# First attention of a two-layer transformer kernel: when the small steps of TensorE are put between the units

**Profile.** One profiled execution on the slowest core, in us unless ns is written; L12 is line 12 of the kernel. 1 busy time (PEld: TensorE's weight loads), 2 busy tenths in 40 slices (PEclk: granted clock), 3 DMA queues, 4 the chain that ended last, 5 costly groups with the idle time before them and its releaser, 6 DMA issues.

```text
span 530.2 us, 11554 instructions
## 1 busy us (share of the span) xinstructions
PE 483.2 (91%) x4423; PEld 189.1 (36%) x4423; DVE 387.8 (73%) x1072; ACT 422.9 (80%) x488; POOL 315.5 (60%) x365
## 2 busy tenths in 40 slices
PE   9789999989999999899999988998898889889895
PEld 7522233323333233233322333333333333334344
DVE  3557787887768878877787686868686868676676
ACT  3389998989989889898898887878687867767852
POOL 5654565785666747856574476767675757363311
PEclk9899999999999999999999999999899999999999
DMA  6832032230231312403301111121212121210000
GB/s 254 251 115 74 30 125 46 81 108 14 101 100 52 123 26 85 117 1 120 80 34 39 21 62 32 61 52 62 51 61 52 61 52 61 53 42 22 11 21 23
DMA packets 62778, 36.81 MB, mean 69 GB/s; under 512 B 33120, under 2 KB 59904, under 8 KB 62592
## 3 DMA queue, kind: packets, MB, share of 16 engines
q1 hardware_dynamic: 61328, 34.98, 21.7%
q10 hardware_dynamic: 1392, 1.05, 0.6%
HBM read 9.40 MB, written 5.64 MB: 28 GB/s over the span
## 4 chain that ended last, share of the span: by engine, by line
PE 46%; DVE 15%; POOL 10%; ACT 10%; SPq 7%; DMA 7%; issue 4%; ACTq 1%; DVEq 0%; POOLq 0%
PE o_bank L1012 18%; ACT probs L806 9%; POOL post_normed L545 5%; PE scores L952 4%; PE scores L955 4%; DMA pre_xt<-turned_dram 4%; PE aux_bank L896 3%; PE aux_bank L917 3%; DVE scores L1127 3%; SPq L611 2%; SPq L617 2%; SPq L586 2%; DMA keys_dram<-key_parts 2%; PE aux_bank L925 2%; PE aux_bank L922 2%
## 5 line engine op out<-in xcount | busy, mean ns | idle before, releaser
L806 ACT ACTIVATE probs<-scores 128x1024 f32<-128x1024 f32 (+1 forms) x448 | 404.6, 967 | 83.5 <-DVE scores L1127 67.1
L1127 DVE TENSOR_TENSOR scores<-scores,pack_fold 128x256 f32<-128x256 f32 x256 | 106.2, 426 | 54.9 <-PE scores L955 52.8
L1012 PE MATMUL o_bank<-probs,v_heads 128*32 128x512 f32 x1024 | 136.4, 604 | 4.3 <-DVE o_blocks L1214 4.3
L1012 PE MATMUL o_bank<-probs,v_shared 128*32 128x512 f32 (+3 forms) x1024 | 89.5, 445 | 0.0
L955 PE MATMUL scores<-stack 32*128 32x256 f16 (+3 forms) x512 | 66.4, 298 | 3.2 <-DMA stack<-parts 2.7
L968 PE MATMUL scores<-stack 32*128 32x256 f16 (+3 forms) x512 | 44.9, 305 | 13.4 <-ACT probs L806 12.3
L1127 DVE TENSOR_TENSOR scores<-scores,pack_rest 128x256 f32<-128x256 f32 x128 | 50.5, 422 | 9.0 <-PE scores L968 8.1
L952 PEld LDWEIGHTS scores<-stack 32*128 32x128 f16 x384 | 16.4, 91 | 103.4 <-ACT probs L806 91.4
L689 POOL TENSOR_TENSOR residual<-gated,residual 128x512 f32<-128x512 f32 x15 | 19.3, 1287 | 55.7 <-DVE gated L1266 55.7
L952 PE MATMUL scores<-stack 32*128 32x256 f16 (+2 forms) x384 | 47.8, 278 | 3.1 <-ACT probs L806 2.8
L545 POOL TENSOR_SCALAR pre_normed<-residual,pre_moments,pre_rstd 128x128 f32<-128x128 f32 x60 | 48.1, 812 | 2.6 <-POOL pre_rstd L670 2.5
(11 more groups left out here) (163 smaller groups left out, 661.0 us busy)
## 6 DMA issues: line engine op xcount, KB each, us to landing
stack<-parts SPq DMA_DIRECT2D x154, 128.0 KB, 2.1
turned_dram<-blocks_turned SPq DMA_DIRECT2D x13, 256.0 KB, 2.2
pre_xt<-turned_dram SPq DMA_DIRECT2D x52, 64.0 KB, 2.6
pack_rest<-pack_rest_dram SPq DMA_DIRECT2D x1, 1821.0 KB, 10.1
out_dram<-residual SPq DMA_DIRECT2D x7, 256.0 KB, 2.3
stack<-keys_dram SPq DMA_DIRECT2D x32, 32.0 KB
stack<-parts ACTq DMA_DIRECT2D x6, 128.0 KB, 2.6
pack_fold<-pack_fold_dram SPq DMA_DIRECT2D x1, 576.0 KB, 6.0
```

Of the source, the lines that this page charges most:

```text
L806: act.activation(dst, src, ACT.Exp, scale=scale / (LIFT * LIFT)).then_inc(exp_done, 1)
L1012: last = pe.matmul(o_bank[32 * j:32 * j + 32, q0:S], v, probs[:, g % 4, j, col:col + S - q0], start=first, stop=final and kt == 3)
L1127: dve.tensor_tensor(blocks, blocks, table_ap(table, 2), op).then_inc(diag_done, 1)
```

**Timings so far.**

| what | value |
|---|---|
| time, median of 3 runs | 528.54 us (528.4 to 530.48) |
| profiled execution | 531.96 us, span 530.2 us |
| PE (TensorE matmul) busy | 483.2 us, 91% |
| ACT (ScalarE) busy | 422.9 us, 80%; exponentials 404.6 us, mean 967 ns |
| DVE (VectorE) busy | 387.8 us, 73% |
| POOL (GpSimd) busy | 315.5 us, 60% |
| chain that ended last | PE 46%, DVE 15%, POOL 10%, ACT 10% of the span |

**Computes.**

```python
x = x + attn_a(layernorm(x))   # 16 heads of 8, decay by distance, softmax over 512 keys
x = x + ffn(layernorm(x))
x = x + attn_b(layernorm(x))   # rotated, causal, one key/value head shared
x = x + ffn(layernorm(x))      # x is (8, 512, 128)

def attn_a(x):
    q, k, v = x @ Wq, x @ Wk, x @ Wv
    latent = (k + v) @ W_down_kv
    k, v = latent @ W_up_k, latent @ W_up_v
    scores = einsum('bhqd,bhkd->bhqk', heads(q), heads(k)) * scale * decay
    out = einsum('bhqk,bhkd->bhqd', softmax(scores), heads(v))
    return merge(out) @ Wo

def ffn(x):
    x_prev = shift(x, 1)                       # one position back
    r = sigmoid((mu_r * x + (1 - mu_r) * x_prev) @ W_r.T)
    k = (mu_k * x + (1 - mu_k) * x_prev) @ W_k.T
    return r * (square(relu(k)) @ W_v.T)
```

**Change tried.** In the jobs of kind A the auxiliary steps stand in the even units, with norms alone in unit 1. The last step of the feed-forward (`ffn_v`, its gate on VectorE and the addition on GpSimd) is done at the start of the next job, as `late_ffn_v`; for job 7 that is the first job of kind B. The steps of VectorE move with them. In units 2 and 10 TensorE does no products; the products due there, the first of each half, are done in unit 3 or 11, ahead of that unit's own.

```diff
@@ -98,12 +98,10 @@
     if n == 0:
         return [(u, name, BOTH) for u, name in ((2, "pre_xt"), (3, "q"), (4, "k"), (7, "norms"), (9, "v"))]
     if kind_of(n) == "A":
-        steps = [(0, "pre_xt", BOTH)] if n == 1 else []
-        steps += whole(1, "q")
-        steps += [(4, "wo", BOTH)] + (whole(5, "v") + whole(7, "k") if nxt == "A" else whole(5, "kv"))
-        return steps + [(9, "norms", BOTH),
-                        (10, "post_xt", BOTH), *whole(12, "ffn_k"), (14, "ffn_r", BOTH), (15, "ffn_v", BOTH)]
-    steps = []
+        steps = whole(0, "pre_xt" if n == 1 else "late_ffn_v") + whole(1, "norms") + whole(2, "q") + whole(4, "wo")
+        steps += whole(6, "v") + whole(8, "k") if nxt == "A" else whole(6, "kv")
+        return steps + whole(10, "post_xt") + whole(12, "ffn_k") + whole(14, "ffn_r")
+    steps = whole(0, "late_ffn_v") if n == B else []
     if nxt:
         steps += [(1, "q", BOTH)]
     steps += [(3, "wo", BOTH)]
@@ -272,6 +270,8 @@
             return banks[name][h][:, 0:HALF]
 
         def copied(n, name):
+            if name == "ffn_v" and kind_of(n) == "A":
+                return AUX_AT[n + 1, "late_ffn_v"] + 1
             return AUX_AT[n, name] + 1
 
         def act_empties(n, name):
@@ -734,6 +734,8 @@
 
             for n in range(JOBS):
                 nxt = next_kind(n)
+                if 1 < n <= B:
+                    add_gated(n - 1)
                 if n and n + 2 < JOBS:
                     next_inputs(n)
                 if nxt == "A":
@@ -761,7 +763,7 @@
                     square(n + 1)
                 if n == 0:
                     next_inputs(n)
-                if n:
+                if n >= B:
                     add_gated(n)
             for h in range(2):
                 tiles = slice(2 * h, 2 * h + 2)
@@ -885,6 +887,8 @@
                         pe.wait_ge(mixed_r, n)
                     elif name == "ffn_v":
                         pe.wait_ge(k_acted, n)
+                    elif name == "late_ffn_v":
+                        pe.wait_ge(k_acted, n - 1)
                 if name == "pre_xt":
                     for t, c in tiles:
                         last = pe.transpose(aux[:, c], ln["pre"]["normed"][:, t, :], ident)
@@ -920,7 +924,7 @@
                 elif name == "ffn_r":
                     for t, c in tiles:
                         last = pe.matmul(aux[:, c], mix_r[:, c], w["w_r"], start=True, stop=True)
-                elif name == "ffn_v":
+                elif name in ("ffn_v", "late_ffn_v"):
                     for t, c in tiles:
                         last = pe.matmul(aux[:, c], act_k[:, c], w_v_half[:], start=True, stop=True)
                 if 1 in halves:
@@ -1053,11 +1057,15 @@
                     steps = [(name, halves) for at, name, halves in aux_steps(n) if at == u]
                     if kind_of(n) == "A":
 
+
+                        late, caught_up = u % 8 == 2, u % 8 == 3
                         scores_a(n, u, 0)
-                        if steps:
+                        if caught_up:
+                            behind(g - 1)
+                        elif steps and not late:
                             behind(g)
                         scores_a(n, u, 1)
-                        if not steps:
+                        if caught_up or not (steps or late):
                             behind(g)
                     else:
                         scores_b(n, u)
@@ -1316,44 +1324,46 @@
                     diagonal(n, u, 0)
                     if u == 0:
                         pre_sums(n, range(2))
-                    if u == 1:
-                        pre_sums(n, range(2, TILES))
-                        ln_variance("pre", n + 3)
+                    if u == 1 and n > 1:
+                        gate_ffn(n - 1)
                     if u == 2:
-                        scale_o(n - 1, 1)
+                        read_norms(n)
                     if u == 3:
+                        turn_o(n - 1)
+                    if u == 4:
                         fold(QP, n, "q") if nxt == "A" else swap_q(n)
                     if u == 5:
                         post_sums(n, range(2))
                     if u == 6:
                         ln_variance("post", n)
                     if u == 9 and nxt == "A":
-                        fold(KM, n, "k")
+                        fold(KP, n, "k")
                     if u == 10:
-                        read_norms(n)
+                        take_o(n, 0)
                     if u == 11:
                         scale_o(n, 0)
                     diagonal(n, u, 1)
-                    if u == 0 and n == 1:
-                        copy_turned(n, "pre")
-                    if u == 7:
-                        turn_pre(n)
+                    if u == 0:
+                        if n == 1:
+                            copy_turned(n, "pre")
+                        pre_sums(n, range(2, TILES))
+                        ln_variance("pre", n + 3)
                     if u == 1:
                         take_o(n - 1, 1)
                     if u == 2:
+                        scale_o(n - 1, 1)
+                    if u == 3:
                         fold(QM, n, "q") if nxt == "A" else rope_cos(n)
-                    if u == 3:
-                        turn_o(n - 1)
                     if u == 4:
                         add_attention(n)
                     if u == 5:
                         post_sums(n, range(2, TILES))
                     if u == 6:
+                        turn_pre(n)
+                    if u == 7:
                         place_v(n) if nxt == "A" else rope_key(n)
-                    if u == 8:
-                        fold(KP, n, "k") if nxt == "A" else place_v(n)
                     if u == 9:
-                        take_o(n, 0)
+                        fold(KM, n, "k") if nxt == "A" else place_v(n)
                     if u == 10:
                         copy_turned(n, "post")
                     if u == 11:
@@ -1366,13 +1376,13 @@
                         mix(n, 1)
                     if u == 13:
                         relu(n)
-                    if u == 15:
-                        gate_ffn(n)
 
             def job_b(n):
                 nxt, pre, final = next_kind(n), n + 2 < JOBS, n == JOBS - 1
                 for u in range(UNITS["B"]):
                     diagonal(n, u, 0)
+                    if u == 1 and n == B:
+                        gate_ffn(n - 1)
                     if u == 0 and pre:
                         pre_sums(n)
                     if u == 2:
```

**Predicted.** TensorE was taken to set the pace where steps crowd, ScalarE where there are none. At most 2.0 us a job saved, less 0.8 to 1.0 us of new waits, left about 7 us over seven jobs: 521.5 us, range 515.5 to 528.

**After the run.** The edit cost 4.2% of the run time.

The kernel after takes 550.88 us (median of 4 runs, 549.6 to 554.01), the kernel before beside it 528.47 us. The ratio is 1.042, with a 95% interval of 1.037 to 1.048: 22 us slower, where 7 us faster was forecast.

The account below looks back on a forecast made before the run.

Parts of the forecast that it names:

- most of the 0.8 us wait: Ahead of ffn_k in each job: post_xt before the products gives about 1 us more, removing most of the mix_k wait.
- the change removes no step and only idle time can go: Jobs 1 to 7 of the first attention: nine steps stay in each job; at most 2.0 us of idle time goes.
- the 1.09 us that the prediction gave: TensorE in a job of the first attention: the time the prediction set for one step.
- 0.8 to 1.0 us for q: Start of each job: new waits, q behind norms in the single bank and steps in units 0 and 1, give this back.
- the 0.6 us wait for o_bank: Ahead of a half's first products, TensorE waits for VectorE to empty o_bank; putting those products off should remove it.
- about 1.0 us a job left, 7 us in all: Net gain over the seven jobs 1 to 7: at most 2.0 us a job, less 0.8 to 1.0 us of new waits.
- the ffn_v of job 7 only moves into job 8: End of the first attention's jobs: job 7's late ffn_v was taken as merely moved into job 8.
- The way to the other side that was named: Norms, q and GpSimd's normalisation hold TensorE 2.5 us or more a job; 532 us; slower by over 0.5% given 0.08.

**Why the prediction was wrong.**

The main cause of the 22 us is the place of two steps: k one unit later and norms moved from unit 9 to unit 1. With v, k and norms put back and all the rest of the change kept, the kernel took 533.5 us, against 550.9 us with the whole change and 531.6 us for the kernel before, run beside it. With v and k alone put back it took 542.3 us. In a job of the first attention this is 36.9 us with the whole change, 36.0 with v and k put back, 34.4 with norms put back as well, and 34.9 before. So norms costs more in a job, 1.6 us against 0.9; with k late, two jobs in five also lost 1.3 us each to a lower clock.

**The mechanism.** A job of the first attention is two stretches in series. From ffn_k (the step of TensorE that follows mix_k) to the next k the chain runs mostly over TensorE; from k to ffn_k GpSimd makes four parts of the two folded keys (0.61, 1.16, 0.61 and 1.16 us) and then part_k (1.57 us), and mix_k on VectorE and ffn_k wait for it. Before, TensorE's own work in the second stretch was about as long as GpSimd's: GpSimd was done 0.5 us before it was asked for part_k. The change took a unit without a step (1.3 us) and norms out of the second stretch and put them into the first, where q then waited 1.4 us for norms. The first stretch grew from 23.9 to 26.7 us; the second shrank only from 11.0 to 10.2 us, because GpSimd's queue fills it. A job went from 34.9 to 36.9 us. The later k alone, made on the kernel before, took a job to 36.3 us and the kernel to 538.8 us.

**The forecast that post_xt, standing ahead of the products, gives VectorE and GpSimd about 1 us more before ffn_k and takes away most of the 0.8 us wait.** This is the step that failed. It followed only one of the two chains that meet at part_k, the one from post_xt, and took GpSimd to be free. Post_xt was copied in time, but part_k stood behind the key parts in GpSimd's queue and started 2.1 us later. TensorE's wait ahead of ffn_k rose from 0.8 to 1.7 us. VectorE stood 2.3 us at mix_k with the diagonals behind it, so ScalarE idled for 2.8 us in one piece. The table multiplication of the next scores came after mix_k, at 160.97 us, although TensorE had written its scores by 158.2. The Trainium skill, in Trainium Architecture — The Big Picture, section Inside one NeuronCore, describes the engines as separate instruction streams that meet only at semaphores, and in Perfetto Trace Analysis, section Tensor Engine Instruction (MATMUL, LD_WEIGHTS), calls VectorE, ScalarE and GpSimd strict FIFO. The trace agrees.

**The forecast that the change removes no step and only idle time can go.** Right as far as it goes, and the reason why the total misled. The busy time of VectorE, ScalarE and GpSimd stayed the same to within a microsecond. What changed is which work stands beside which: norms in unit 9 ran while GpSimd worked, norms in unit 1 did not. Nor does every step take the 1.09 us that the prediction gave: post_xt takes 0.60 us and norms 0.3, and the smallest cost most, by where it stood.

**The forecast of 0.8 to 1.0 us for q, which must wait until norms is out of the single bank, and for two steps in units 0 and 1.** The wait was seen and was too small: 1.4 us for the wait of q alone, since VectorE does a diagonal, take_o and another diagonal before it reads norms. But taking the wait away is not enough. With norms in unit 5 the wait was gone and a job kept 36.1 of its 36.9 us; with v and k put back, norms in unit 13 waited 1.1 us for relu instead. Only back in unit 9, beside GpSimd's work, was it free, though the step behind it waits 0.6 us there.

**The forecast that putting off the first products takes away the 0.6 us wait for o_bank.** Right: that wait is gone. With the products back in turn, and the rest of the change kept, TensorE waited for o_bank for 13.5 us in eleven waits, yet the kernel took 548.3 us, so in the kernel after the putting off changed little.

**The forecast of about 1.0 us a job left, 7 us in all.** A gain exists, at half the size, once v, k and norms stand where they stood: 34.38 us a job instead of 34.90. It comes with the late ffn_v, the even spacing elsewhere and the put-off products together; which of them gives it was not tried.

**The forecast that the ffn_v of job 7 only moves into job 8.** It costs there. Job 8 took 29.3 us instead of 27.3; TensorE waits 2.2 us instead of 0.6 for GpSimd's post_normed, with the late addition and the other work of GpSimd ahead of it. That the addition is the cause was not tried alone.

**The clock and the first jobs were not in the sum.** In two of five intervals a job took 38.2 us instead of 36.9: behind the wait of 1.7 us ahead of ffn_k the granted clock was 0.52 from 198 to 200 us, about the lower of the two levels (1.2 of 2.4 GHz), and ffn_k took 2.04 us instead of 1.10. The kernel before, with 0.8 us of wait there, kept its clock at 1.00. The Trainium skill, TensorE: Matmul & The Clock Gate, section What's actually happening, names these two levels and says that activity releases the throttle; that the slow rows come right behind an idle TensorE fits that. Up to the mix_k of job 1 another 4.7 us are lost. In job 0 putting off unit 2's products sets two units' products ahead of q at the low clock of the start, 1.67 and 1.69 us in the chain, and q comes 4.8 us after the transposition ahead of it instead of 3.0. In the six other kernels with products put off it was 4.6 to 4.8 us five times and 3.2 once, where the same products took 1.07 us each; with the products in turn it was 3.0 us again. So this costs 1.8 us at the low clock. Job 1 loses 2.4 us, in the main like the jobs behind it, and 0.5 us is a later start.

**The way to the other side that was named** was norms and q back to back in one bank, and GpSimd's input normalisation behind the late addition, at 532 us. The wait of q behind norms was part of the cause; the input normalisation was not: with it in the same place and v, k and norms put back a job took 34.38 us. The chain through the key parts was not thought of, and the range ended 23 us too low.

**What to carry to other kernels.**

Before moving a step, find the work of other engines that runs beside it, and follow every chain that meets at the next join, the one through the helper engine's queue too: in the kernel before, an idle gap of only 0.5 us on GpSimd ahead of part_k said that this chain was all but critical. A step that takes 0.3 us of TensorE can be free in one stretch and cost over 1 us a job in another. When removing a wait only makes it reappear at another operation (here mix_k, then mix_r when part_k was moved up on GpSimd, and o_bank when the products were put back in turn), measure the distance between fixed points of the loop rather than the waits.

**What the runs showed of the hardware.**

The granted clock fell behind idle times of 1.4 to 1.8 us of TensorE: in two of five jobs of the kernel after, and in every job of the kernel with both norms in unit 5 and part_k moved up. One such wait does not decide it: with only v and k put back TensorE waited 1.4 us ahead of q in every job, and the clock stayed at 1.00. In the three kernels with v and k put back at units 5 and 7 every slice of 20 us from 80 to 300 us read 1.00. PE's busy time rose by 7 us from 483.2 to 490.2 us with the same 4423 matmuls. I estimate that the low clock accounts for it: the mean granted clock was 0.976 of 552.2 us after and 0.988 of 530.2 us before, which leaves 6.9 us more of missing clock. The Trainium skill warns in the opening note of Perfetto Trace Analysis that matmul busy time is a bad measure of how close a kernel is to its limit because matmuls are pipelined. This case agrees from another side: 91% busy before and 89% after said nothing of the 2 us a job in between.
